# Expert blocks of 128 rows in place of 256, written out without loops

## What was changed

A block becomes 128 rows. By the same formula, (4096 - 8) // 128 + 8, a pass now has 39 blocks: 4992 rows in place of 5888. Each block is one xs tile, one hidden bank of 512 columns, one ReLU, one split and one output scatter. The low part of the second weights is now multiplied separately and added in the same bank columns, which removes VectorE's addition of the two halves. The second product runs two blocks behind the first. The expert numbers are packed eight to a word, and TensorE takes them out by shift and mask; weight addresses are computed ahead of the waits. All loops are written out. Rings of xs and ysb have 6 places of 128 rows (4 of 256 before); the ring of loaded output tiles has 8 places (4, or 12 for the second group).

```diff
-BR = 2 * P
+BR = P
 NB = (TG * P * TOP_K - E) // BR + E
-XS_RING, YS_RING, XN_RING, YG_RING, XNT_RING = 4, 4, 4, 4, 3
+XS_RING, YS_RING, XN_RING, YG_RING, XNT_RING = 6, 6, 4, 8, 3
+HRING, LAG = 4, 2
...
-            TD = T_PLACES * TC // ((ROUNDS - 2) * ROUND)
+            TD = 2 * T_PLACES * TC // ((ROUNDS - 2) * ROUND)
...
-                        if toeplitz and not start and not end:
-                            c = (r - 1) * (ROUND * TD) + u * TD
+                        if toeplitz and not start and not end and u % 2 == 0:
+                            c = (r - 1) * (ROUND // 2 * TD) + u // 2 * TD
                             load_toeplitz(c, TD, c, s_toep)
...
-                pool.wait_ge(s_yc, n + 1)
-                for a in range(2):
-                    row = rowid[:, n % YS_RING, a:a + 1].bitcast(U32)
-                    pool.indirect_dma_start(
-                        out=pair_y[layer][g], out_offset=bass.IndirectOffsetOnAxis(ap=row, axis=0),
-                        in_=ysb[:, n % YS_RING, a, :], in_offset=None).then_inc(s_yst[a][n % YS_RING], 16)
+                pool.wait_ge(s_ya, n + 1)
+                pool.wait_ge(s_rowid, n + 1)
+                row = rowid[:, n % YS_RING:n % YS_RING + 1].bitcast(U32)
+                pool.indirect_dma_start(
+                    out=pair_y[layer][g], out_offset=bass.IndirectOffsetOnAxis(ap=row, axis=0),
+                    in_=ysb[:, n % YS_RING, :], in_offset=None).then_inc(s_yst[n % YS_RING], 16)
...
-                    upto = min(TG * TOP_K, 8 + 3 * i // 2)
+                    upto = min(TG * TOP_K, 5 + i)
...
-                    if i < TG:
-                        outputs_of_tile(pool, layer, 0, i)
+                    if 0 <= i - 3 < TG:
+                        outputs_of_tile(pool, layer, 0, i - 3)
...
-                def output(n, v):
-                    dve.wait_ge(s_ya, n + 1)
-                    y = YB[v % 2][:, :].rearrange("p (a s c) -> p a s c", a=2, s=2)
-                    place = ysb[:, v % YS_RING, :, :]
-                    V.tensor_tensor(place, y[:, :, 1, :], place, ALU.add).then_inc(s_yc, 1)
...
+                def hidden(n):
+                    word = pe.snap(er[(n - base) // EW], min_val=0, max_val=(1 << EBITS * EW) - 1)
+                    e = place[n] = pe.snap((word >> (EBITS * ((n - base) % EW))) & (E - 1), min_val=0, max_val=E - 1)
+
+                    for k in range(HC):
                         for s in range(2):
-                            at = s * BR + a * P
-                            last = nc.tensor.transpose(b[0:CH, at:at + P], xs[:, v % XS_RING, a, s * P:s * P + CH], ident16[:, :])
-                    last.then_inc(s_xt, 1)
-
-                def hidden(n, v, e):
+                            pe.lower_val(e * P * 2 + (nc.lookup_mloc(f"w1p{s}{k}").addr + 2 * (P - 1)))
                     pe.wait_ge(s_xtc, n + 1)
...
+                def output(n):
+                    e = place.pop(n)
+                    parts = [w2p[k][:, bass.ds(e * 2 * D + s * D, D)] for k in range(HC) for s in range(2)]
+                    for part in parts:
+                        pe.lower_ap(part)
+                    pe.wait_ge(s_hl, n + 1)
...
+                        high, low = parts[2 * k:2 * k + 2]
+                        at = slice(k * BR, (k + 1) * BR)
+                        mm(o, hh[:, n % HRING, at], high, k == 0, False)
+                        mm(o, hl[:, n % HRING, at], high, False, False)
+                        mm(o, hh[:, n % HRING, at], low, False, False)
+                    mm(o, sel3[:, bass.ds(e, 1)].to_broadcast([P, P]), b2rows[:, :], False, True).then_inc(s_y, 1)
```

More of the change, by code:

```diff
@@ L18 @@
 ROUNDS = -(-NB // ROUND)
+EW, EBITS = 8, 3
+WORDS = -(-NB // EW)
 STATES_PER_BLOCK = N_STATE // ((ROUNDS - 2) * ROUND)
@@ L42, in conv_blocks, with run_rounds, block_steps @@
     return [0, 1, 2, 3] if g == 0 else [1, 2, 3, 0]
[L45 to L61, removed]
+def run_rounds(base, blocks):
+    for r in range(ROUNDS):
+        blocks(base + r * ROUND, r, r == 0, r == ROUNDS - 1)
+def block_steps(end):
+    return range(NB - (ROUNDS - 1) * ROUND if end else ROUND)
 NORMS = {("router", 0, 0): TG, ("router", 0, 1): TG, ("conv_a", 1, 1): TG // 2, ("conv_b", 1, 1): TG // 2,
@@ L74, in norm_base @@
     return sum(NORMS[k] for k in keys[:keys.index((kind, layer, g))])
-def output_ring(g):
-    return YG_RING + XS_RING if g == G - 1 else YG_RING
 def first(n, count):
-    return isinstance(n, int) and n < count
+    return n < count
 def macaron_kernel(nc, x, log_dt, s4_b, s4_c, s4_d, w1, b1, w2, b2, wg, bg, out):
@@ L131, in macaron_kernel @@
         wdiag = sb("wdiag", [2, 4])
-        xs = sb("xs", [P, XS_RING, 2, ROW], F16)
+        xs = sb("xs", [P, XS_RING, ROW], F16)
         xt = sb("xt", [P, 2, 2 * BR], F16)
-        hsplit = sb("hsplit", [P, 4, HC * BR], F16)
-        hh, hl = hsplit[:, 0:2, :], hsplit[:, 2:4, :]
-        ysb = sb("ysb", [P, YS_RING, 2, D])
+        hsplit = sb("hsplit", [P, 2 * HRING, HC * BR], F16)
+        hh, hl = hsplit[:, 0:HRING, :], hsplit[:, HRING:, :]
+        ysb = sb("ysb", [P, YS_RING, D])
         yg = sb("yg", [P, YG_RING, TOP_K, D])
-        rowid = sb("rowid", [P, YS_RING, 2], I32)
+        rowid = sb("rowid", [P, YS_RING], I32)
         ids = sb("ids", [P, TOP_K, TG], I32)
@@ L172, in macaron_kernel @@
         prob = sb("prob", [P, LAYERS * G, TOP_K, TG])
-        et1 = between[0:1, 1024:1024 + NB * E].rearrange("p (j e) -> p j e", e=E)
-        et2 = sb("et2", [1, NB])
-        etab = sb("etab", [1, LAYERS * G * NB], I32)
+        et1 = xm[0:1, :, :].rearrange("p a c -> p (a c)").bitcast(F16)[:, 0:WORDS * EW * E].rearrange("p (j e) -> p j e", e=E)
+        et2 = sb("et2", [1, WORDS, EW])
+        et3 = sb("et3", [1, WORDS])
+        epack = sb("epack", [1, WORDS, EW])
+        etab = sb("etab", [1, LAYERS * G, WORDS], I32)
         prio = sb("prio", [P, E])
@@ L178, in macaron_kernel @@
         one8 = sb("one8", [P, E])
[L179 to L182, removed]
+        tstart = sb("tstart", [1, WORDS * EW], F16)
         tview = toep[:, :, :].rearrange("p a b -> p (a b)").bitcast(F32)
@@ L266, in macaron_kernel @@
         s_route = sem("s_route")
+        s_tab = sem("s_tab")
         s_scat = sems("s_scat", SC_SEMS)
@@ L276, in macaron_kernel @@
         s_ya = sem("s_ya")
-        s_yc = sem("s_yc")
-        s_yst = [sems(f"s_yst{a}", YS_RING) for a in range(2)]
-        s_yg = [sems(f"s_yg{g}_", output_ring(g)) for g in range(G)]
+        s_yst = sems("s_yst", YS_RING)
+        s_yg = [sems(f"s_yg{g}_", YG_RING) for g in range(G)]
         s_part = sem("s_part")
@@ L295, in outputs_of_tile @@
             if t == 0:
-                for a in range(2):
[L297 to L300, removed]
+                for r in range(YS_RING):
+                    eng.wait_ge(s_yst[r], 16 * len([n for n in range((q + 1) * NB) if n % YS_RING == r]))
+            before = q * TG + max(t - YG_RING + 1, 0)
             if before:
@@ L303, in outputs_of_tile @@
             rows = pair_y[layer][g][SPARE:, :].rearrange("(k t p) c -> p t k c", k=TOP_K, p=P)[:, t, :, :]
-            eng.dma_start(yplace[t % ring], rows).then_inc(s_yg[g][t % ring], 16)
+            eng.dma_start(yg[:, t % YG_RING, :, :], rows).then_inc(s_yg[g][t % YG_RING], 16)
         block = ctx.enter_context(nc.Block())
@@ L350, in load @@
                         sp.wait_ge(s_rowid, n - (XS_RING - 1))
-                    rows = slot_x[layer][g][bass.ds((n - base) * BR, BR), :].rearrange("(a p) c -> p a c", p=P)
-                    sp.dma_start(xs[:, v % XS_RING, :, :], rows).then_inc(s_xs[v % XS_RING], 16)
+                    rows = slot_x[layer][g][bass.ds((n - base) * BR, BR), :]
+                    sp.dma_start(xs[:, n % XS_RING, :], rows).then_inc(s_xs[n % XS_RING], 16)
                 def blocks(n0, r, start, end):
-                    for u, v in block_steps(base, end):
-                        load(n0 + u, v)
+                    for u in block_steps(end):
+                        load(n0 + u)
                         if toeplitz and start and u == 2:
@@ L362, in blocks @@
                             sp.wait_ge(s_kinvc, 1)
-                        if toeplitz and not start and not end:
-                            c = (r - 1) * (ROUND * TD) + u * TD
+                        if toeplitz and not start and not end and u % 2 == 0:
+                            c = (r - 1) * (ROUND // 2 * TD) + u // 2 * TD
                             load_toeplitz(c, TD, c, s_toep)
-                run_rounds(sp, base, blocks)
+                run_rounds(base, blocks)
             def load_outputs(layer, tiles):
@@ L386, in _ @@
                 sp.dma_start(out_t[:, t:t + 2, :], xa[:, t:t + 2, :]).then_inc(s_out, 16)
-            sp.wait_ge(s_xt, LAYERS * G * NB)
-            ring = output_ring(G - 1)
+            ring = YG_RING
             load_outputs(1, range(ring))
@@ L564, in experts, with copy_xt, relu @@
                 base = lg_of(layer, g) * NB
```

(170 more changed lines are left out.)

27 lines of the change are left out of this document (10 added, 17 removed).

## What the kernel has to compute

```python
def _L0_ffn_ref(x, W1, b1, W2, b2, Wg, bg):
    gate_scores = softmax(einsum('btc,ce->bte', x, Wg) + bg)
    h = relu(einsum('btc,ech->bteh', x, W1) + b1)          # 128 -> 512
    expert_out = einsum('bteh,ehc->btec', h, W2) + b2      # 512 -> 128
    topk_scores, topk_idx = top_k(gate_scores, 2)
    top_probs = softmax(topk_scores)
    sel = take_along_axis(expert_out, topk_idx[..., None], axis=2)
    return sum(sel * top_probs[..., None], axis=2)

x = x + 0.5 * _L0_ffn_ref(layernorm(x), ...)
x = x + s4_convolution(layernorm(x))      # y = irfft(rfft(x) * rfft(kernel)) + D * x
x = x + 0.5 * _L0_ffn_ref(layernorm(x), ...)
```

## The kernel as it stood

| what | value |
|---|---|
| median of 3 runs | 597.51 us (597.43 to 598.6) |
| profiled execution | 598.14 us, span 596.4 us |
| PE busy | 394.9 us, 66% |
| DVE busy | 405.3 us, 68% |
| ACT busy | 274.4 us, 46% |
| POOL (GpSimd) busy | 341.3 us, 57% |
| chain that ended last | POOL 27%, DVE 22%, PE 20%, issue 17%, DMA 10% |
| output scatters, POOL L476 | 184, 977 ns each |
| input scatters, POOL L465 | 128, 1004 ns each |

### Profiler output for the unedited kernel

One profiled execution on the slowest core, in us unless ns is written; L12 is line 12 of the kernel. 1 busy time (PEld: TensorE's weight loads), 2 busy tenths in 40 slices (PEclk: granted clock), 3 DMA queues, 4 the chain that ended last, 5 costly groups with the idle time before them and its releaser, 6 DMA issues.

```text
span 596.4 us, 15625 instructions
## 1 busy us (share of the span) xinstructions
PE 394.9 (66%) x4794; PEld 340.7 (57%) x4795; DVE 405.3 (68%) x1232; ACT 274.4 (46%) x611; POOL 341.3 (57%) x390
## 2 busy tenths in 40 slices
PE   0410422997777778787885993506997677999930
PEld 0410422876666766666583993505985566988830
DVE  8799884698776668999399668622644334787726
ACT  2400641798774555554324601403655334666610
POOL 3004787677777686665200006776777777788760
PEclk9999999999899999999555555556999997999985
DMA  7998112232232699971370401113332323444517
GB/s 228 408 414 363 45 45 84 82 86 84 80 81 84 198 366 367 312 247 46 89 215 2 143 5 37 49 53 87 95 89 80 83 79 90 114 124 119 163 59 212
DMA packets 77284, 83.54 MB, mean 140 GB/s; under 512 B 9113, under 2 KB 67633, under 8 KB 76721
## 3 DMA queue, kind: packets, MB, share of 16 engines
q1 hardware_dynamic: 65090, 58.09, 30.8%
q0 software_dynamic: 11520, 24.73, 12.5%
q10 hardware_dynamic: 624, 0.08, 0.1%
HBM read 47.91 MB, written 34.96 MB: 139 GB/s over the span
## 4 chain that ended last, share of the span: by engine, by line
POOL 27%; DVE 22%; PE 20%; issue 17%; DMA 10%; ACT 2%; SPq 1%; DVEq 0%; POOLq 0%; ACTq 0%
PE bank L1051 16%; POOL pair_y L476 14%; POOL slot_x L465 11%; DMA xs<-slot_x 4%; DVE hsplit L874 3%; DVE xa L914 3%; DMA pair_y<-ysb,rowid 2%; PE bank L1072 2%; DVE st L689 2%; DMA xs<-pair_y 2%; PE bank L1103 2%; POOL yg L304 1%; DVE ysb L881 1%; DMA yg<-pair_y 1%; DVE toep L989 1%
## 5 line engine op out<-in xcount | busy, mean ns | idle before, releaser
L476 POOL DMA_INDIRECT pair_y<-ysb,rowid x184 | 179.8, 977 | 77.0 <-issue 49.5
L1051 PE MATMUL bank<-w2p,hsplit 128*128 x1472 | 140.2, 250 | 39.8 <-DVE hsplit L874 38.0
L465 POOL DMA_INDIRECT slot_x<-xrow,slots x128 | 128.6, 1004 | 40.2 <-issue 34.8
L874 DVE SCALAR_TENSOR_TENSOR hsplit<-bank,hsplit 128x512 f16<-128x512 f32 x184 | 119.3, 685 | 46.4 <-ACT hsplit L577 44.9
L1051 PEld LDWEIGHTS bank<-w2p,hsplit 128*128 128x128 f16 x1472 | 114.5, 99 | 61.6 <-issue 51.4
L1051 PE MATMUL bank<-xt,w1p 128*128 128x256 f16 x1104 | 140.3, 278 | 0.9 <-ACT xt L570 0.9
L1051 PEld LDWEIGHTS bank<-xt,w1p 128*128 x1104 | 105.4, 100 | 14.9 <-issue 1.4
L577 ACT ACTIVATE hsplit<-bank 128x512 f16<-128x512 f32 x184 | 106.6, 600 | 10.8 <-PE bank L1051 6.7
L586 ACT ACTIVATE ysb<-bank 128x256 f32<-128x256 f32 x92 | 35.4, 384 | 116.9 <-PE bank L1051 84.8
L570 ACT ACTIVATE xt<-bank 127x512 f16<-127x512 f16 x92 | 54.6, 596 | 45.3 <-PE bank L1103 44.2
L526 ACT ACTIVATE hsplit<-xa,nmr,rstd 128x128 f32<-128x128 f32 x80 | 37.6, 496 | 70.3 <-DVE nmr L678 57.6
(11 more groups left out here) (150 smaller groups left out, 403.6 us busy)
## 6 DMA issues: line engine op xcount, KB each, us to landing
toep<-kern_d SPq DMA_DIRECT2D x16, 896.0 KB
slot_x<-toep SPq DMA_DIRECT2D x4, 2967.0 KB, 19.0
xs<-slot_x SPq DMA_DIRECT2D x92, 129.0 KB
toep<-in_L_ffn_W_dram SPq DMA_DIRECT2D x2, 2048.0 KB, 13.9
yg<-pair_y POOLq DMA_DIRECT2D x32, 128.0 KB
toep<-kern_d SPq DMA_DIRECT2D x2, 2048.0 KB, 8.3
pair_y<-ysb,rowid POOLq DMA_INDIRECT x184, 2.2
xa<-in_L_attn_x_dram SPq DMA_DIRECT2D x4, 512.0 KB, 6.5
```

Source lines behind the costliest of these rows:

```text
L465: pool.indirect_dma_start(out=slot_x[layer][g], out_offset=bass.IndirectOffsetOnAxis(ap=slots[:, q, k, t:t + 1].bitcast(U32), axis=0), in_ ...
L476: pool.indirect_dma_start(out=pair_y[layer][g], out_offset=bass.IndirectOffsetOnAxis(ap=row, axis=0), in_=ysb[:, n % YS_RING, a, :], in_of ...
L874: V.scalar_tensor_tensor(hl[:, v % 2, half], HB[2 * (v % 2) + j][:, :], 0.0, hh[:, v % 2, half], ALU.max, ALU.subtract).then_inc(s_hl, 1)
L1051: return nc.tensor.matmul(o, lhsT=a, rhs=b, start=start, stop=stop)
```

## Measured

Faster: a run takes 4.4% less time than it did.

The changed kernel takes 571.51 us (median of 4, 570.04 to 573.04) against 598.06 us for the kernel before on the same chip: a ratio of 0.9555, 95% interval 0.953 to 0.958, some 26.5 us less. The profiled execution took 571.18 us, with a span of 569.4 us (596.4 before).

What follows compares the result with a forecast made beforehand. The prediction took GpSimd's transfers to bound passes one and three, GpSimd and TensorE pass four, and the DMA engines pass two's middle. It summed 597.5 - 9 - 10 - 9 - 9 + 2 to about 563 us, 80% range 548 to 584.

Steps and rivals of the forecast that it cites:

- Passes one, three and four: GpSimd's indirect transfers: seven fewer at 1.27 us save 8.9 us in each pass, counted as 9 us.
- both engines full: Pass four: TensorE 49.2 of 50 us busy, GpSimd's 43 transfers about 52 us; 9 us counted as saved.
- Matmuls of 128 columns keep the column rate: TensorE in pass four: a block of 128 costs about 1.5 us, so 69 us falls to 59 us.
- The adverse case: TensorE's sequencer, with 17 weight addresses per block, needs over 2.5 us per block; about 620 us; slower 0.09.
- Pass two: DMA engines hold its middle 60 us, nothing won there; blocks outside that stretch save about 10 us.
- seven blocks outside the middle become half blocks: Pass two, outside the DMA-held stretch: 3.5 x 3 us, about 10 us saved.
- VectorE is last nowhere: All passes: VectorE loses its additions but is last nowhere in a pass; no time counted for it.
- The small terms: Costs of a shallower ring behind the final stores and a longer table computation, together some 2 us.
- shallower ring behind the final stores: Cost at the final stores, part of some 2 us together with the longer table computation.
- longer table computation: Cost of computing the table, part of some 2 us together with the shallower ring.

## Afterwards

### Why the prediction was right on the time, and wrong on one pass

The main cause of the 26.5 us is GpSimd's stream of indirect transfers. A pass of 39 blocks of 128 rows issues 39 output scatters where 23 blocks of 256 rows issued 46, and each costs that engine 0.97 us and 0.30 us of issue. With seven scatters a pass put back, to a table that nobody reads, and blocks, rows and matmuls left as after the change, the kernel took 603.5 us against 598 before the change: passes one, three and four grew by 10.3, 9.3 and 8.6 us, and the gain was gone. The loss of 32 us is 5 us more than 21 transfers of 1.27 us; where the rest comes from is open.

**Passes one, three and four: right.** The forecast was 7 x 1.27 = 8.9 us for each. Measured were 7.3, 8.9 and 9.3 us, 25.5 of the 27.0 us between the two profiled spans. An engine that issues one transfer behind another is priced by their count, and rounding experts up to 128 rows lowers the count of 128-row scatters. TensorE's busy share hid this: in pass four it was 49 of 50 us before and still 45 of 50 after. There the forecast had both engines full, and both had to give way: 23 blocks of 2.98 us on TensorE are about 69 us, so fewer scatters alone could hardly have brought the pass to 64.0 us. No run changes the scatters and keeps TensorE's blocks.

**Matmuls of 128 columns keep the column rate: right.** Twelve took 0.67 us, 56 ns each, and a block 1.52 us where 1.5 us had been forecast; the granted clock there was 1.00, TensorE's 2.4 GHz level. The adverse case, a sequencer held up by 17 weight addresses a block, did not come. Its price was added up wrongly: four passes of 98 us in place of about 90 us add some 30 us, which gives about 628 us and not 620. The Trainium skill, "TensorE: Matmul & The Clock Gate", section "Back-to-back issue gap", puts a sustained stream of weight loads and matmuls of 128 columns at about 81 ns a matmul. By that page a block of 27 would take an estimated 2.2 us; the rows show 56 ns and 1.52 us, and the measurement decides.

**Pass two: the step that failed.** It was forecast to fall by 10 us, on the ground that the DMA engines hold its middle, that seven blocks outside the middle become half blocks, and that VectorE is last nowhere. It took 2.6 us more, 91.7 against 89.1. VectorE paces its middle after the change: from 215 to 262 us it was busy for 43.2 of 47 us and waited once, for 0.2 us. In a block of 2.86 us there, the block itself is 0.8 us of VectorE's work and about 2.0 us are a step on finished tiles. The change made blocks smaller and left these 20 steps at one to a block. So 20 neighbouring blocks took 56.1 us, of which 36.3 us are the steps, which a smaller block does not shorten, and the other 19 have no step. SyncE, which issues a Toeplitz load with every second block, slowed with them: from 200 to 262 us it waited 45.3 us for VectorE's copies of row numbers, and the DMA engines, full from 230 to 260 us before, stood at 0.74.

The premise was already off for the kernel before. There the steps lay beside 20 of 23 blocks, and VectorE waited only 0.2 us from 228 to 284 us; TensorE's matmuls waited 9.2 us for VectorE in that time and 0.3 us for loaded rows. The DMA engines held the pass until about 230 us, and VectorE after that, although the DMA share read 1.00 until 260 us. The forecast read this share as the only bound and passed over VectorE's 28.2 of 30 us in the same window.

Two runs show it. With the same steps at two of every three blocks, pass two fell from 91.7 to 82.6 us and the kernel to 566.35 us. With statistics and convolution input taken behind the pass, and the loads of the tiles left where they were, pass two took 80.7 us, so it is VectorE's work and not those loads. TensorE's granted clock is no rival: its mean was 0.89 from 215 to 262 us, so a part of that stretch ran at the 1.2 GHz level, but TensorE's matmuls waited 12.4 us there for VectorE, and VectorE did not wait for TensorE. With the steps spread out the pass is 6.5 us shorter than before the change, two thirds of the 10 us forecast. Rings and Toeplitz bytes were the same in both runs, so neither holds pass two at 91.7 us.

The Trainium skill, "Perfetto Trace Analysis", section "Optimization Strategy", says that where the most-contended engine changes over time, interleaving the regimes can help. The run with the steps spread out agrees: VectorE full for 50 us beside blocks that wait for it turned into the same work over a longer part of the pass, 9.2 us shorter.

**The small terms, and some luck.** Two microseconds of cost were forecast for a shallower ring behind the final stores and a longer table computation; the rest after the last scatter grew by 0.2 us. That ring is not shallower: the second group's output tiles had 8 places before (4 of their own and the 4 of the loaded rows, not 12 in all), and have 8 after. Two stretches for which nothing was forecast fell by 2.3 and 2.0 us, ahead of the first scatter and between the mixtures. No run isolates either, and the second did not come back in the run with the steps spread out (72.6 us, as before the change). Forecast -34.5 and measured -26.5 us thus differ by pass two's 12.6 us and pass one's 1.7 us, less some 6 us for which nothing, or a cost, had been forecast. That these covered about half of pass two's miss is luck, not mechanism.

### What to carry to other kernels

When a tile size is halved, list everything that is scheduled per tile. Work whose amount is fixed, attached one piece to a block, becomes denser and can turn its engine into the bound of that stretch, as VectorE did here at 2.86 us a block. And price an engine that only issues transfers by their number: here the three passes that lost seven transfers each gave 25.5 of 27.0 us. A window in which two engines are near full has two bounds; which of them holds the time is read from the waits, not from the shares, and easing one says nothing yet about the time.

### What the runs showed of the hardware that was not expected

Writing the loops out gained nothing by itself: the kernel before without loops was 0.5% slower, 601.63 against 598.35 us, while the bytes of its largest instruction queue rose from 0.46 to 0.72 MB. Why is open; no run separates code loading from other effects.

An indirect scatter of 128 result rows cost GpSimd nearly the same everywhere: 0.98 us on average before and after, 0.97 us for the second scatters into a table that nobody reads, and 0.98 us from 204 to 258 us of the kernel before, where the DMA engines are full. Back to back, 0.30 us of issue came on top.

A DMA share of 1.00 did not mean that the engines waited for transfers: from 230 to 260 us of the kernel before the share was 1.00, while VectorE was busy for 28.2 of 30 us, and from 228 to 284 us TensorE's matmuls waited 0.3 us for loaded rows and 9.2 us for VectorE.
